# Reordered beginnings of two state space stages, and cross-attention scores over 64 rows, in a two-layer decoder

### What is the reference?

```python
# state space block, for each batch (d_inner 512, d_state 16)
xz = h @ in_proj            # "in" (first half) and "z" (second half)
xc = silu(causal_conv4(x_half) + conv_b)
dt, Bm, Cm = split(xc @ x_proj)               # "xp"
dt = softplus(dt @ dt_proj + dt_b)            # "dt"
A = -exp(A_log)
h_t = exp(dt_t * A) * h_{t-1} + (dt_t * xc_t) * Bm_t
y_t = sum_n h_t[n] * Cm_t[n]
y = (y + D * xc) * silu(z);  out = y @ out_proj

# second cross attention: 16 heads of 16, causal, batch by batch
score = q @ k.T / 4 ; probs = softmax(masked score); out = (probs @ v) @ Wo + bo
```

### What was edited?

Seven things, in one diff. The convolution diagonals that ScalarE makes are split: those of channel block 3 come after the first copy of "in", the others after the SiLUs. In round 0 the statistics of batches 1 to 3 move from before the convolutions to steps 1 (ScalarE) and 4 (VectorE). The first decays come ahead of dt 2 and dt 3. The first ring of PSUM pairs is taken in the order 2, 0, 1. The rows home of batches 1 to 3 are loaded to free slots of `sz`, `xc`, `dt` instead of to `m.row`, and the rows of B and C wait only for batch 0's. The scores of batches 1 to 3 in the second cross attention contract 64 rows instead of 49. The 15 added rows are set to zero by eight DMAs.

```diff
@@ mamba_make
-    m.a = [k.psum[:, 2 * i:2 * i + 2, :] for i in range(RING_A)]
+    m.a = [k.psum[:, 2 * i:2 * i + 2, :] for i in (2, 0, 1)]
-    m.diag = c(L + "diagonals", 1)
+    m.diag = c(L + "diagonals", 2)
@@ mamba_home / mamba_sp
-    return m.row[:, b, 0, :, :].rearrange("p a (t c) -> p (a t) c", c=D)
+    place = m.row[:, 0, 0, :, :] if b == 0 else (m.sz, m.xc, m.dt)[b - 1][:, 4:6, :]
+    return place.rearrange("p a (t c) -> p (a t) c", c=D)
-        sp.wait_ge(*m.home(B - 1))
+        sp.wait_ge(*m.home(0))
@@ mamba_conv_pool
+        if m.rnd and b == 1:
+            pool.wait_ge(*m.home(2))
@@ mamba_pe
-            if s:
-                pe.wait_ge(*m.gated(s - 1))
+            pe.wait_ge(*(m.gated(s - 1) if s else m.diag(1)))
@@ mamba_act
-    for j in range(12):
-        act.activation(m.dg[:, j, :], k.ident, ACT.Identity, scale=pv(k, L + "cw", 16)[:, 4 + j:5 + j])
+    cw = pv(k, L + "cw", 16)
+    mamba_item_act(k, m, act, "in", 0, 0)
+    for j in range(8, 12):
+        g = act.activation(m.dg[:, j, :], k.ident, ACT.Identity, scale=cw[:, 4 + j:5 + j])
+    g.then_inc(*m.diag.up)
+    for j in range(1, 4):
+        mamba_item_act(k, m, act, "in", 0, j)
+    mamba_silu_act(k, m, act, 0)
+    for j in range(8):
+        act.activation(m.dg[:, j, :], k.ident, ACT.Identity, scale=cw[:, 4 + j:5 + j])
     for j in range(4):
         g = act.activation(m.dg[:, 12 + j, :], k.ident, ACT.Identity, scale=pv(k, L + "D", 4)[:, j:j + 1])
     g.then_inc(*m.diag.up)
-    for j in range(4):
-        mamba_item_act(k, m, act, "in", 0, j)
-    if m.rnd == 0:
-        for j in range(1, B):
-            x_stats_act(k, act, 4 * m.rnd + j)
-        act.activation(m.t0[:, 4:NT], k.xmv[:, 4:NT, 1], ACT.Sqrt).then_inc(*m.dev.up)
-    mamba_silu_act(k, m, act, 0)
     mamba_item_act(k, m, act, "xp", 0, 0)
     mamba_item_act(k, m, act, "dt", 0, 0)
     mamba_soft_act(k, m, act, 0, 0, 0, 1)
-    for j in range(1, 4):
-        mamba_item_act(k, m, act, "dt", 0, j)
-    act.wait_ge(*m.drawn(LEAD - 1))
+    mamba_item_act(k, m, act, "dt", 0, 1)
     act.wait_ge(*m.a_neg(0))
     act.wait_ge(*m.zeros(1))
+    act.wait_ge(*m.drawn(mamba_use("in", 0, 3)))
     mamba_decay_act(k, m, act, 0)
+    act.wait_ge(*m.drawn(mamba_use("dt", 0, 1)))
     mamba_decay_act(k, m, act, 1)
+    for j in range(2, 4):
+        mamba_item_act(k, m, act, "dt", 0, j)
     mamba_soft_act(k, m, act, 0, 1, 1, 4)
...
-        if m.rnd and i == 1:
+        if i == 1:
             for j in range(1, B):
                 x_stats_act(k, act, 4 * m.rnd + j)
+            if m.rms:
+                act.activation(m.t0[:, 4:NT], k.xmv[:, 4:NT, 1], ACT.Sqrt).then_inc(*m.dev.up)
@@ mamba_dve
-        for j in range(1, B):
-            x_inverse_dve(k, dve, j)
-            dve.wait_ge(*k.inv_dev(j))
-        mamba_rms_dve(k, m, dve, 1, slice(4, NT))
-        mamba_shift_dve(k, m, dve)
...
-        if m.rnd and i == 4:
+        if i == 4:
             for j in range(1, B):
                 x_inverse_dve(k, dve, 4 * m.rnd + j)
             dve.wait_ge(*k.inv_dev(4 * m.rnd + B - 1))
+            if m.rms:
+                mamba_rms_dve(k, m, dve, 1, slice(4, NT))
             mamba_shift_dve(k, m, dve)
@@ xattn1_make
+    m.none = al([16, T // 2], "zeros")
+    m.none_in, m.padded = c("x1zeros", 1), c("x1rows_padded", 8, 16)
@@ x1_scores_pe
+    if b == 1 and u == 0:
+        pe.wait_ge(*m.padded(7))
+    rows = 64 if b else 49
     for i in range(2):
         lo = 64 * i
-        p = pe.matmul(ps[:, i, 0:W], kk[lo:lo + 49, g, 128 * kt:128 * kt + 128], q[lo:lo + 49, g, 128 * kt:T], start=True, stop=True)
+        p = pe.matmul(ps[:, i, 0:W], kk[lo:lo + rows, g, 128 * kt:128 * kt + 128], q[lo:lo + rows, g, 128 * kt:T], start=True, stop=True)
@@ xattn1_sp, after x1_max_sp(k, m, sp, 0)
+def x1_padding_sp(k, m, sp):
+
+    sp.wait_ge(*m.none_in(0))
+    zeros = m.none[0:15, :].unsqueeze(1).to_broadcast([15, 16, T // 2])
+    for buf in (m.kk[1], m.q[1], m.kk[0], m.q[0]):
+        for i in range(2):
+            sp.dma_start(buf[64 * i + 49:64 * i + 64, :, :].rearrange("p g (a c) -> p (g a) c", a=2).bitcast(F32), zeros).then_inc(*m.padded.up)
@@ xattn1_pool, after the mask
+    pool.memset(m.none[:, :], 0.0).then_inc(*m.none_in.up)
```

More of the change, by code:

```diff
@@ L3033, in xattn1_sp @@
     x1_max_sp(k, m, sp, 0)
+    x1_padding_sp(k, m, sp)
     sp.dma_start(k.route.wr[:, :, :], k.d["m1wr"]).then_inc(*k.route.w_r.up)
```

### What does the profiler show before the change?

One profiled execution on the slowest core, in us unless ns is written; L12 is line 12 of the kernel. 1 busy time (PEld: TensorE's weight loads), 2 busy tenths in 40 slices (PEclk: granted clock), 3 DMA queues, 4 the chain that ended last, 5 costly groups with the idle time before them and its releaser, 6 DMA issues.

```text
span 2840.3 us, 31738 instructions
## 1 busy us (share of the span) xinstructions
PE 2442.2 (86%) x10916; PEld 1587.7 (56%) x10916; DVE 2112.2 (74%) x3160; ACT 1494.1 (53%) x2616; POOL 1030.5 (36%) x749
## 2 busy tenths in 40 slices
PE   5989887688998899968995798897779998899998
PEld 2333432367777565747884234333334444799998
DVE  4899999799996465437894899999865553567776
ACT  5676574355664222325884765766314335367773
POOL 1989998200000000010221599988612135100004
PEclk8999998899999799978997899999878757899999
DMA  4032140580000000012331320303073131255653
GB/s 175 1 120 69 51 144 0 169 276 1 24 1 1 35 1 30 9 65 100 137 127 52 120 96 24 120 22 108 0 121 97 43 62 62 86 183 210 213 205 93
DMA packets 99562, 245.33 MB, mean 86 GB/s; under 512 B 9165, under 2 KB 63321, under 8 KB 92234
## 3 DMA queue, kind: packets, MB, share of 16 engines
q1 hardware_dynamic: 86490, 220.46, 23.7%
q0 software_dynamic: 5376, 14.70, 1.6%
q10 hardware_dynamic: 7536, 8.13, 1.1%
HBM read 187.96 MB, written 48.81 MB: 83 GB/s over the span
## 4 chain that ended last, share of the span: by engine, by line
PE 42%; DVE 26%; ACT 12%; issue 8%; POOL 8%; DMA 1%; SPq 1%; ACTq 1%; POOLq 1%; DVEq 0%
DVE psum L748 7%; PE psum L493 5%; PE psum L109 5%; PE psum L111 4%; PE psum L110 4%; POOL bu L368 4%; PE psum L116 3%; ACT WH L3325 3%; POOL ch L409 2%; ACT g L3472 2%; PE psum L1406 2%; DVE ch L763 2%; PE psum L1392 2%; PE psum L2777 2%; DVE ch L748 2%
## 5 line engine op out<-in xcount | busy, mean ns | idle before, releaser
L368 POOL TENSOR_TENSOR bu<-u,row 128x1024 f32<-128x1024 f32 x254 | 595.5, 2357 | 157.6 <-DMA row<-Ascr 54.5
L493 PE MATMUL psum<-ch,ident 128*128 128x512 f32 x1024 | 518.5, 640 | 120.4 <-DVE ch L763 63.9
L748 DVE TENSOR_TENSOR_SCAN psum<-psum,bu 128x1024 f32<-128x1024 f32 x210 | 479.9, 2285 | 36.2 <-ACT psum L585 35.0
L493 PEld LDWEIGHTS psum<-ch,ident 128*128 128x128 f32 x1024 | 193.5, 202 | 409.7 <-issue 174.0
L585 ACT ACTIVATE psum<-dt,A 128x511 f32<-128x511 f32 x512 | 332.2, 681 | 0.4
L763 DVE TENSOR_TENSOR ch<-psum,row 128x1024 f32<-128x1024 f32 x210 | 256.6, 1222 | 5.7
L3472 ACT ACTIVATE g<-psum,bias 128x256 f32<-128x256 f32 x248 | 101.1, 470 | 133.8 <-PE psum L111 129.7
L3294 POOL DMA_INDIRECT R<-m1res,gi x26 | 26.1, 1005 | 340.0 <-DMA m1res<-ob 323.8
L109 PE MATMUL psum<-WH,hs 128*128 128x256 f32 x496 | 145.3, 293 | 4.9 <-DVE hs L3552 2.2
L109 PE MATMUL psum<-xT,WH 128*128 128x256 f32 x496 | 142.4, 287 | 7.6 <-DVE xT L3515 7.6
L1760 POOL MEMSET ones<- 128x128 f32 x1 | 0.2, 204 | 407.1 <-ACTq L3617 407.1
(11 more groups left out here) (418 smaller groups left out, 6214.7 us busy)
## 6 DMA issues: line engine op xcount, KB each, us to landing
W<-in_m1W SPq DMA_DIRECT2D x24, 2052.0 KB, 8.7
row<-Ascr SPq DMA_DIRECT2D x64, 512.0 KB, 5.5
row<-Bscr SPq DMA_DIRECT2D x64, 512.0 KB, 5.5
m1buf<-zt SPq DMA_DIRECT2D x8, 2048.0 KB, 16.7
W<-in_m0W SPq DMA_DIRECT2D x16, 1024.0 KB, 5.4
m1res<-ob ACTq DMA_DIRECT2D x23, 256.0 KB, 5.2
m0buf<-zt SPq DMA_DIRECT2D x2, 2064.0 KB, 19.5
xe<-m0buf SPq DMA_DIRECT2D x8, 516.0 KB, 8.0
```

What stands on the lines that cost most here:

```text
L368: e.tensor_tensor(m.bu[i % 3][:, :, :], u, m.row[:, g, 0, :, :], ALU.mult).then_inc(*m.fed.up)
L493: p = pe.matmul(m.y, k.ident, m.ch[i % RING_C][:, j, :], start=False, stop=g == UNITS - 1 and j == 1)
L748: dve.tensor_tensor_scan(to, flat, m.bu[i % 3][:, :, :].rearrange("p a n -> p (a n)"), 0.0, ALU.mult, ALU.add).then_inc(*m.scan.up)
```

### How long did it take before?

| what | value |
|---|---|
| median of the runs | 2821.45 us |
| profiled execution: own time, span | 2842.08 us, 2840.3 us |
| granted TensorE clock, mean | 0.909 |
| PE busy | 2442.2 us (86%) |
| DVE busy | 2112.2 us (74%) |
| ACT busy | 1494.1 us (53%) |
| POOL busy | 1030.5 us (36%) |
| chain that ended last | PE 42%, DVE 26%, ACT 12%, issue 8%, POOL 8% |

### Did it help?

The edit hardly moved the run time (-0.34%).

| | before | after |
|---|---|---|
| median of 20 runs each | 2823.73 us (2817.66 to 2842.74) | 2813.41 us (2809.87 to 2819.98) |
| ratio, 95% interval | | 0.9966, [0.9954, 0.9979] |
| profiled execution: own time, span | 2842.08, 2840.3 us | 2819.98, 2818.1 us |
| granted TensorE clock, mean | 0.909 | 0.919 |
| PE busy | 2442.2 us | 2414.1 us |

The change took about 10 us off, 0.34%. The profiled execution of the kernel before took 2842.08 us, which is slower than 19 of its 20 timed runs, so the 22.2 us between the two spans overstate the change; what differs must be read stage by stage.

The account below looks back on a forecast made before the run. The prediction took waits on statistics and convolutions to bound the first stage's start, rows home the second's rows, and TensorE at clock 0.59 the cross attention. Gains of 6 + 4 + 4 = 14 gave 2807 us, range 2791 to 2822.

Parts of the forecast that it names:

- The beginning of the first stage: First state space stage: with later statistics in step 4, convolutions begin near 18 us and xp near 29.3, 8.8 us sooner.
- What follows from it: First state space stage: rows, decay 2 and GpSimd's steps all follow from the earlier xp; net gain about 6 us.
- The give-back in steps 1 to 4: First state space stage: two table loads and small steps put into steps 1 to 4 give back about 2.5 us.
- The order of dt and of the decays: State space stage: decay 0 and 1 move forward, but decay 2, which carried the chain, has the same work ahead.
- The rows home in the second stage: Second state space stage: rows waiting for batch 0 alone go out when xp is drawn, at 1573, not 1577.23; gain 4 us.
- The zeros "are 2 MB written off the path": Second cross attention: the zeros written for the added rows are 2 MB off the path.
- The 64 rows and the clock: Second cross attention: sixteen more rows add no columns and may keep the granted clock up; 4 us, guessed between 0 and 20.
- The strongest way against: Whole kernel: the strongest way to not being faster, giving about 2828 us; within 0.5% had 0.43, slower 0.05.
- early gains absorbed: The early gains are absorbed where GpSimd and VectorE take turns; no size or chance of its own.
- the padding's writes holding up loads: Second cross attention: the padding's writes hold up loads of the scores; no size or chance of its own.
- the clock: The clock of the matmuls shifts against the stages by some 10 us; no chance of its own.

### Why the forecast held as a whole, and which of its steps failed

Forecast were 2807 us, from gains of 6, 4 and 4 us in the first state space stage, the second and the cross attention, with a range of 2791 to 2822; measured were 2813.4 against 2823.7 us before, a ratio of 0.9966 [0.9954, 0.9979]. The direction and the range were right, but by a sum whose parts missed in opposite ways: the two state space stages gave 13 us instead of 10, and the cross attention seems to have lost about 4 instead of gaining 4. The gain was 10 us instead of 14, and so lies within the half per cent that had been given the smaller chance (0.43 against 0.52 for faster by more).

The main cause of the outcome: the earlier beginnings of the two state space stages gained 13 us. The other half of the change, the zero rows and the 64-row scores, gave none to it and by the medians took about 4 us back, which is not clear of the spread of the runs. With the reordering alone the kernel took 2809.4 us over runs of 2802 to 2825, and the kernel before, measured with it, 2822.7. With the DMAs of zeros added and the scores left at 49 rows it took 2818.0, 8.6 more. With 64 rows besides, which is the changed kernel, it takes 2813.4, 4.6 less. What costs inside that half is clear of the spread: with the DMAs of zeros issued behind the load of the third batch's context instead of ahead of it, the kernel took 2804.4 us (2801 to 2807), 9.1 less than the changed one (2810 to 2820).

Point by point:

- **The beginning of the first stage.** The statistics of the later batches were seen in the chain ahead of VectorE's convolutions, which were to begin near 18 us, and the projection xp near 29.3. They began at 18.88 and 29.62, so this was right. With the statistics put back in this stage, the projection began at 36.98 us and the scan of step 16 came at 116.1 us instead of 110.0 (before the change 118.1; 110.0 to 112.3 in five traces with them moved), so they carry most of it.
- **What follows from it.** A net of 6 us was forecast, measured were 8.1 at step 16 and 9.2 at the last scan (5.8 to 8.1 and 8.1 to 10.1 over the five traces). The mis-sized term is the projection xp: it was left at the 6.50 us of the kernel before, at a granted clock of 0.56 behind a wait of 9.25 us for VectorE's convolutions and their SiLU, and took 3.65 at 1.00 when it followed TensorE's convolution closely.
- **The give-back in steps 1 to 4** was put at 2.5 us and measured 3.3 (11.4 us ahead at the scan of step 2, 8.1 at step 16). Part of it is four small operations of VectorE that took 4.62 us in the new place and 0.74 in the old: see the last section.
- **The order of dt and of the decays** was held to be worth nothing, because decay 2 has the same work ahead of it. In the first stage that holds (last scan at 504.3 us with the order put back, 505.7 and 506.8 with it). In the second it does not: with the order put back that stage took 499.1 us instead of 495.3, even though the scan of step 2 came at the same time. The step "has the same work ahead" looked at decay 2 alone, and the 3.8 us are not to be found there. The scans of steps 0 and 1 came 2.4 us later with the order put back, but they came later in the first stage too (47.6 us against 44.2 to 45.8), where nothing was lost by it, so how the order carries these 3.8 us stays open.
- **The rows home in the second stage.** The rows of B and C were to go out 28.3 us after the first row home, instead of 32.5, once they waited for batch 0 alone; they went at 27.6. Two terms of that were off and offset each other: the convolutions were to free xp 2 us sooner, but xp began as late as before (23.3 us against 23.2), and xp was put at 6.5 us and took 3.6. A gain of 4 us was forecast and the stage gained 4.0 (499.3 to 495.3 us), which is luck in part: with the rows home put back, the stage loses 3.0 us at step 16 but only 1.0 at its end, and with the order of the decays put back it loses 3.8 there.
- **The zeros "are 2 MB written off the path".** This is the step that failed. The writes moved 2 MB as said, but issuing them is not off the path: eight issues kept SyncE's queue for 17.8 us, and the load of the third batch's context stood behind them. TensorE waited 8.2 us for it. With the same eight DMAs issued behind that load, the wait was gone and the kernel took 2804.4 us, 9.1 less than the changed kernel, at the same DMA share (0.76 and 0.74).
- **The 64 rows and the clock** were put at 4 us, as a guess. The size is of that order, which is luck for a guess between 0 and 20: 4.6 us with the zeros issued ahead of the context's load (2818.0 to 2813.4) and 9.8 with the zeros behind it (2814.2 to 2804.4), though 49-row kernels spread over 17 to 28 us. (The rows added are 15, not sixteen, and they are in 192 of the 256 matmuls, as batch 0 keeps 49.) The mean granted clock of the stage was 0.72, 0.79, 0.79 and 0.75 in four traces with 49 rows, and 0.78, 0.80, 0.80 and 0.80 in four with 64, with the same matmuls and PE busy 277.1 and 265.0 us on average. By the Trainium skill (TensorE: Matmul & The Clock Gate, "What's actually happening") the gate is set by how busy the array has been; the traces agree as far as the wait of 8.2 us goes, behind which the clock stood at 0.51 after 1.00. Whether the added rows act in that way was not shown.
- **The strongest way against** named three things: early gains absorbed, the padding's writes holding up loads, and the clock. The second came true in kind, though on the context and not on the scores' loads. The first came true in small: of 11.4 us ahead at step 2 of the first stage 9.2 were left at its last scan, and in the second stage 1.0 of the 3.0 us that the moved rows home gave at step 16 was left at the end; between the two stages the lead stayed (1029.8 us in both kernels). The third is real in single executions, as the cross attention with unchanged code took 331.0 us in one trace and 313.2 in another, but it did not decide the medians.

What stays open: whether the score half as it stands in the change costs anything on balance (2813.4 against 2809.4 us without it), whether zeros in the later place still cost some microseconds (with 49 rows they stood 4.7 us above the reordering alone, within the spread of both), why more rows go with a higher clock, and what the split diagonals and the new order of the PSUM ring are worth by themselves, which was not tried.

### What carries over to other kernels?

A DMA that no engine waits for still has a place on its queue: before adding one, look at what stands behind it there, and put it where that queue waits anyway. Moving small work out of a beginning pays there in full only if its new place is free; and a matmul's duration read behind a wait, here 6.50 us for eight of them at a granted clock of 0.56, is not its duration once the wait is gone (3.65 at 1.00). Where a stage's time varies from run to run with the granted clock, price it from several executions, since one pair of profiles showed 8.8 us of gain where the medians of the runs point to a loss of about 4.

### What did the runs show of the hardware?

Three small operations of VectorE cost far more beside GpSimd at work than at the start, where GpSimd was idle. Ahead of the convolutions, in the kernel before, four of them on 128x12 took 0.17 to 0.23 us each (timeline of DVE):

```profile
27.39 0.17 DVE L648 TENSOR_TENSOR rms<-rms,xrs 128x12 f32<-128x12 f32 x1
27.59 0.17 DVE L650 TENSOR_SCALAR rms<-rms 128x12 f32<-128x12 f32 x1
27.80 0.23 DVE L652 RECIPROCAL rms<-rms 128x12 f32<-128x12 f32 x1
28.06 0.17 DVE L654 TENSOR_TENSOR rms<-xrs,rms 128x12 f32<-128x12 f32 x1
```

In step 4 of the kernel after, beside GpSimd at work (timeline of both):

```profile
64.18 2.37 POOL L370 TENSOR_TENSOR bu<-u,row 128x1024 f32<-128x1024 f32 x1
65.06 0.28 DVE L140 RECIPROCAL xrs<-xsd 128x4 f32<-128x4 f32 x3
65.38 1.20 DVE L656 TENSOR_TENSOR rms<-rms,xrs 128x12 f32<-128x12 f32 x1
66.49 1.27 POOL L358 TENSOR_TENSOR u<-dt,xc 128x512 f32<-128x512 f32 x1
66.61 1.19 DVE L658 TENSOR_SCALAR rms<-rms 128x12 f32<-128x12 f32 x1
67.72 2.35 POOL L370 TENSOR_TENSOR bu<-u,row 128x1024 f32<-128x1024 f32 x1
67.83 0.23 DVE L660 RECIPROCAL rms<-rms 128x12 f32<-128x12 f32 x1
68.09 2.00 DVE L662 TENSOR_TENSOR rms<-xrs,rms 128x12 f32<-128x12 f32 x1
```

Three of them end within 0.05 us of the end of the GpSimd operation that was running (66.58 and 66.55, 67.80 and 67.76, 70.09 and 70.07); the reciprocals are not held. The same durations stand in the trace of the kernel with the zeros and 49 rows (1.20, 1.19, 0.23, 2.00 us). The four took 4.62 us instead of 0.74. The Trainium skill (SBUF — State Buffer, "SBUF: two separate sides") describes the port pair shared by VectorE and GpSimd as an exclusive lock held for a whole instruction, which these ends agree with.

Fifteen zero rows more in a matmul went with a higher granted clock and a narrower spread: the kernels with 49 rows spread over 17 to 28 us in their runs (2813.93 to 2830.46, 2802.15 to 2825.44, 2801.79 to 2829.77), those with 64 rows over 6 and 10 us (2800.6 to 2807.08, 2809.87 to 2819.98). These are 12 runs each with 49 rows, and 6 and 20 with 64. Why the rows count for the clock was not tested.

An issue on SyncE's queue takes 0.43 us when few DMAs are under way and 2.7 to 2.9 us from the fourth of these DMAs on (240 KB each, in 1 KB pieces), while the DMA engines are at a share of 0.76 and move only 89 GB/s.
